# Adding the self-loop of the third graph layer by matmuls with an identity, not by editing the adjacency blocks in SBUF

## What was changed

For pass 3 the saving, the addition and the restoring of the diagonal blocks are taken out, with their two semaphores and all waits on them. In their place `add_self` accumulates the layer 2 states themselves into the open accumulator: four matmuls for each of the 16 rows, each with a state tile (128x64) as the stationary operand and the 128x128 identity as the moving one, into 128 columns of the bank's half that collects layer 2. For rows 4 to 15 it runs behind the first unit of the row; for rows 1, 3 and 2 between two steps of the head, and for row 0 inside the step after them. The addition of layer 1 in pass 1 (`add_one`) stays.

```diff
+            def add_self(bank, half, b):
+
+                pe.wait_ge(*state(2, b))
+                for t in range(TPR):
+                    at = (b * TPR + t) * F
+                    nc.tensor.matmul(half_of(bank, half)[:, t * P:(t + 1) * P], h[0][:, at:at + F], ident[:, :],
+                                     start=False, stop=False)
...
-                            if b == g:
-                                pe.wait_ge(*plus_one(b))
...
-                        elif k == TPR - 1 and b == g:
-                            done.then_inc(diag_used, 1)
...
-                            if b == g:
-                                pe.wait_ge(*restored(b))
...
             head_first(3, FIRST_A[2])
-            head_first(3, FIRST_C[0])
+            add_self(BANK_DOWN[1], 1, 1)
+            add_self(BANK_DOWN[3], 0, 3)
+            add_self(BANK_DOWN[2], 1, 2)
+            head_first(3, FIRST_C[0], behind=lambda: add_self(BANK_DOWN[0], 0, 0))
...
                     if unfinished:
                         finish(2, unfinished.pop())
+                    if i == 0:
+                        add_self(bank, 0, b)
...
                 pe.wait_ge(*diag_arrived(3, b))
-                pe.wait_ge(*plus_one(b))
                 pe.wait_ge(*state(3, b - 1))
-                if b > HEAD:
-                    pe.wait_ge(*restored(b - 1))
...
-            def keep_diag(b):
-                act.wait_ge(*diag_unit_arrived(b))
-                n = ADDED.index(b)
...
-                (three, last), (to_three, to_last) = crossing(diag_unit(b)), kept(b)
-                nc.scalar.copy(to_three, three)
-                nc.scalar.copy(to_last, last).then_inc(diag_kept, 1)
-
-            def restore_diag(b):
...
-                (three, last), (to_three, to_last) = kept(b), crossing(diag_unit(b))
-                nc.scalar.copy(to_three, three)
-                nc.scalar.copy(to_last, last).then_inc(diag_restored, 1)
...
-            def add_one_again(b):
-
-                three, last = crossing(diag_unit(b))
-                dve.wait_ge(*diag_unit_arrived(b))
-                dve.wait_ge(diag_kept, ADDED.index(b) + 1)
                 chain(nc.vector.tensor_tensor(three, three, ident[:, :].unsqueeze(1).to_broadcast([P, 3, P]), ALU.add))
                 nc.vector.tensor_tensor(last, last, ident[:, :], ALU.add).then_inc(diag_plus_one, 1)
```

More of the change, by code:

```diff
@@ L129 @@
 PROLOGUE = (3, 2, 1, 0)
-ADDED = [1, 3, 2, 0] + list(range(HEAD, ROWS))
-USED = [b for b in ADDED if b > 0]
 def gnn_stack(nc, x_in, u_in, stream_in, w1_in, b1_in, w2_in, w3_in, x_out):
@@ L198, in gnn_stack @@
         diag_freed = sem("diag_freed")
-        diag_kept = sem("diag_kept")
-        diag_restored = sem("diag_restored")
         head_done = sem("head_done")
@@ L264, in state @@
             return h_ready, 1 + PROLOGUE.index(b // TPR) if layer == 0 else QUARTERS + rank(layer - 1, b) + 1
[L266 to L286, removed]
         def opened(quad, r):
@@ L472, in _ @@
                     degree_root()
-                if b == 0:
-                    for r in ADDED[:HEAD]:
-                        keep_diag(r)
                 act.wait_ge(*freed((2, b, b + 1)))
@@ L483, in _ @@
             norm_root()
-            for r in ADDED[:HEAD - 1]:
-                restore_diag(r)
             act.wait_ge(head_done, 4 + 2)
@@ L488, in _ @@
             copy_y(1, BANK_DOWN[1], 1)
-            restore_diag(0)
             act.wait_ge(head_done, 4 + 4)
@@ L507, in _ @@
                     copy_hT(3, r)
-                keep_diag(b)
                 if b > HEAD:
@@ L513, in _ @@
                 copy_y(b, BANK_DOWN[b], 0)
-                restore_diag(b)
                 norm_root()
@@ L770, in _ @@
                 pe.wait_ge(*diag_arrived(3, b))
-                pe.wait_ge(*plus_one(b))
                 pe.wait_ge(*state(3, b - 1))
-                if b > HEAD:
-                    pe.wait_ge(*restored(b - 1))
                 for k in range(TPR):
-                    used = mm(bank, 0, 2, b * TPR + k, source_tile(diag_slot(3, b), k), False, False)
+                    mm(bank, 0, 2, b * TPR + k, source_tile(diag_slot(3, b), k), False, False)
                     if b > HEAD:
@@ L779, in _ @@
                                   False, k == TPR - 1)
-                used.then_inc(diag_used, 1)
                 if b > HEAD:
@@ L805, in _ @@
                     pe.wait_ge(y_copied, rank(2, LAST) + 1)
-                    pe.wait_ge(*restored(LAST))
                     bank = BANK_DOWN[LAST]
@@ L958, in add_one @@
             def add_one(b):
-                three, last = crossing(diag_slot(1, b))
+                unit = diag_slot(1, b)
+                three = unit[:, 0:3 * (COLS + P)].rearrange("p (k c) -> p k c", k=3)[:, :, 0:P]
+                last = unit[:, 3 * (COLS + P):UNIT]
                 dve.wait_ge(diag_used, b + 1)
-                chain(nc.vector.tensor_tensor(three, three, ident[:, :].unsqueeze(1).to_broadcast([P, 3, P]), ALU.add))
-                nc.vector.tensor_tensor(last, last, ident[:, :], ALU.add).then_inc(diag_plus_one, 1)
-            def add_one_again(b):
-                three, last = crossing(diag_unit(b))
-                dve.wait_ge(*diag_unit_arrived(b))
-                dve.wait_ge(diag_kept, ADDED.index(b) + 1)
                 chain(nc.vector.tensor_tensor(three, three, ident[:, :].unsqueeze(1).to_broadcast([P, 3, P]), ALU.add))
@@ L1057, in _ @@
                     degrees(2, b)
-            for r in ADDED[:HEAD]:
-                add_one_again(r)
             end_layer_1(0)
@@ L1067, in _ @@
                     take_top(3, r)
-                add_one_again(b)
                 end_layer_2(b)
```

## The computation

```python
h = relu(layernorm(x)); x = x + adj @ dropout(h)                    # layer 0
h = relu(layernorm(x)); x = x + L1(h)  # (adj @ X + X) / deg, concat, W, relu, l2-norm
h = relu(layernorm(x)); x = x + L2(h)                               # layer 2
h = relu(layernorm(x)); x = x + L3(h)  # concat(X, adj @ X / (deg + 1)) @ W.T

def L2(g_data):
    a = g_adj + jnp.eye(n)
    deg = a.sum(axis=1)
    dinv = jnp.where(deg > 0, deg ** (-0.5), 0.0)
    return (dinv[:, None] * a * dinv[None, :]) @ g_data @ W
```

## The kernel as it stood

| what | value |
|---|---|
| median time of 3 runs | 1970.06 us |
| PE busy | 1911.7 us (97%) |
| DVE busy | 894.5 us (45%) |
| ACT busy | 123.2 us (6%) |
| L532 PE acc (ring units) | 1708.0 us, x7744, 595 ns each |
| chain that ended last | PE 88%, DMA 9%, DVE 2% |
| granted TensorE clock | 9 (of 9) in all 40 slices |
| DMA share and rate, 1800 to 1820 us | 1.02, 419 GB/s |
| DMA share and rate, 1820 to 1840 us | 0.70, 257 GB/s |
| DMA share and rate, 1860 to 1880 us | 1.01, 422 GB/s |

### One profiled run, no edit

One profiled execution on the slowest core, in us unless ns is written; L12 is line 12 of the kernel. 1 busy time (PEld: TensorE's weight loads), 2 busy tenths in 40 slices (PEclk: granted clock), 3 DMA queues, 4 the chain that ended last, 5 costly groups with the idle time before them and its releaser, 6 DMA issues.

```text
span 1967.8 us, 22013 instructions
## 1 busy us (share of the span) xinstructions
PE 1911.7 (97%) x9096; PEld 690.0 (35%) x9096; DVE 894.5 (45%) x1130; ACT 123.2 (6%) x307; POOL 11.6 (1%) x29
## 2 busy tenths in 40 slices
PE   5899999999999999999999999999999999999998
PEld 1233333333333333333333333333333333333333
DVE  6365777788888855536455466321111110100221
ACT  0000000000000001100000000111000000000100
POOL 0000000000000000000000000000000000000000
PEclk9999999999999999999999999999999999999999
DMA  9999999998888764776766778496999889999898
GB/s 390 420 421 422 420 422 421 421 408 349 335 336 325 306 273 143 290 309 252 308 252 258 282 294 321 182 373 266 381 373 364 344 297 420 364 357 420 350 423 342
DMA packets 93969, 670.63 MB, mean 341 GB/s; under 512 B 11440, under 2 KB 11440, under 8 KB 12976
## 3 DMA queue, kind: packets, MB, share of 16 engines
q1 hardware_dynamic: 92160, 666.94, 83.8%
q0 software_dynamic: 768, 2.10, 0.3%
q10 hardware_dynamic: 944, 0.20, 0.1%
HBM read 667.09 MB, written 2.10 MB: 340 GB/s over the span
## 4 chain that ended last, share of the span: by engine, by line
PE 88%; DMA 9%; DVE 2%; SPq 0%; issue 0%; ACT 0%; POOL 0%; DVEq 0%
PE acc L532 83%; DMA ring<-stream_in 6%; DMA diag<-stream_in 3%; PE Z L573 3%; PE TOP L613 1%; PE HT_DEG L590 1%; PE HT_DEG L604 1%; SPq L311 0%; DVE h L902 0%; SPq L297 0%; ACT y L368 0%; DVE row_sum L940 0%; DVE row_sum L946 0%; DVE squares L864 0%; DVE centred L862 0%
## 5 line engine op out<-in xcount | busy, mean ns | idle before, releaser
L532 PE MATMUL acc<-ring,h 128*64 128x512 f32 x7744 | 1708.0, 595 | 46.2 <-DMA ring<-stream_in 39.6
L532 PEld LDWEIGHTS acc<-ring,h 128*64 128x64 f32 x7744 | 549.1, 137 | 1102.9 <-issue 1032.0
L940 DVE TENSOR_TENSOR row_sum<-row_sum,ring 128x2048 f32<-128x2048 f32 x190 | 435.6, 2292 | 13.7 <-DMA ring<-stream_in 8.4
L894 DVE TENSOR_TENSOR z_sb<-Z,deg_rsqrt 128x256 f32<-128x256 f32 x16 | 6.8, 425 | 330.5 <-PE Z L573 330.4
L532 PE MATMUL acc<-diag,h 128*64 128x512 f32 x448 | 103.2, 593 | 3.6 <-DMA diag<-stream_in 2.1
L940 DVE TENSOR_TENSOR row_sum<-ring 128x2048 f32<-128x2048 f32 x25 | 57.3, 2293 | 71.9 <-DMA ring<-stream_in 70.0
L573 PEld LDWEIGHTS Z<-below,y 128*128 128x128 f32 x512 | 62.0, 191 | 51.2 <-issue 27.6
L375 ACT COPY y<-acc 64x512 f32<-64x512 f32 x45 | 26.2, 582 | 855.8 <-PE acc L532 814.8
L573 PE MATMUL Z<-below,y 128*128 128x64 f32 x512 | 70.5, 281 | 0.9 <-DVE y L1011 0.9
L532 PEld LDWEIGHTS acc<-diag,h 128*64 128x64 f32 x448 | 33.8, 137 | 67.7 <-issue 63.8
L1002 DVE TENSOR_TENSOR x<-TOP,x 128x256 f32<-128x256 f32 x16 | 6.8, 425 | 102.4 <-PE TOP L613 102.4
(11 more groups left out here) (71 smaller groups left out, 412.7 us busy)
## 6 DMA issues: line engine op xcount, KB each, us to landing
ring<-stream_in SPq DMA_DIRECT2D x604, 1024.0 KB, 10.5
diag<-stream_in SPq DMA_DIRECT2D x28, 1024.0 KB, 10.6
x<-x_in SPq DMA_DIRECT2D x4, 512.0 KB, 7.1
h<-u_in SPq DMA_DIRECT2D x4, 512.0 KB, 8.0
x_out<-x POOLq DMA_DIRECT2D x16, 128.0 KB, 5.5
below<-w_in ACTq DMA_DIRECT2D x6, 16.0 KB, 7.4
above<-w_in ACTq DMA_DIRECT2D x4, 16.0 KB, 6.6
bias<-b_in ACTq DMA_DIRECT2D x1, 32.0 KB, 12.1
```

What stands on the lines that cost most here:

```text
L532: return nc.tensor.matmul(half_of(bank, half), h[layer % 2][:, J * F:(J + 1) * F], moving, start=start, stop=stop)
L940: nc.vector.tensor_tensor(row_sum[:, :], before, slot(key)[:, :], ALU.add).then_inc(unit_summed, 1 if count > 1 else 2)
```

## Forecast, written ahead of the run

TensorE was taken to bound the third pass: 16 insertions x 1.03 = 16.5 us, less 0.5 us of vanished waits, gives 1970.1 + 16.0 = 1986 us, range 1981.5 to 1990 us.

## Measured

Slower: a run takes 0.57% more time than it did.

The changed kernel takes 1981.38 us (median of 5 runs, 1980.59 to 1981.70) against 1970.06 us before: 11.3 us more, a ratio of 1.0057 (95% interval 1.0046 to 1.0068). It is slower, as forecast, but by less than the forecast 16 us, and 0.12 us under the lower bound of the stated range, 1981.5 us. The five runs reach from 0.9 us under that bound to 0.2 us over it. The profiled span grew from 1967.8 to 1979.4 us.

The account below looks back on a forecast made before the run.

Parts of the forecast that it names:

- TensorE bounds the pass, so added matmuls show in full: Third pass: TensorE has few waits from 1215 us on, so time added to it should shift the load stream as well.
- The price of a pass: Added matmuls: passes follow at about 0.11 us, read from TOP's weight loads, so eight passes cost at least 0.86 us.
- Draining and refilling on top: Each insertion: TOP's 0.3 us on top of its passes would make 1.2 us; 1.03 us was taken.
- Sixteen equal insertions: Third pass: 16 insertions of 8 passes, each priced at 1.03 us, 16.5 us in all.
- What the dropped handshakes return: TensorE's waits in the third pass: 0.5 us of vanished waits, at best the 1.6 us with no releaser shown.
- The rival that the insertions hide beside the other half (1968.5 us): Insertions hide beside the other half's matmuls and dropped handshakes return 1.6 us; no chance of its own, faster 0.02.

## Looking back

### Why the prediction was right in direction and wrong in size

The main cause of the slowdown is TensorE's time for the 64 added matmuls. Without them the changed kernel took 1967.9 us in place of 1981.4 us, so they cost 13.5 us. Against that, the removed saving, adding and restoring gave 1.6 us back at one place.

Three terms of the forecast's sum were mis-sized: a surcharge for draining and refilling TensorE, the taking of all 16 insertions as equal, and what the dropped handshakes return. An insertion is the four matmuls that one row's self-loop needs, recorded as eight passes; the head is rows 0 to 3 of the third pass, and the width of the weights (64 or 128) is that of the stationary operand. Delays by row are read from a small product, Z, that ends each row and comes in the same order in both traces: the start of the same Z after less before.

**TensorE bounds the pass, so added matmuls show in full: right.** The delay of the row-ending products grows with every insertion except at row 5, where a wait fell away. It is 11.7 us when the last insertion's row has ended and 11.6 us at the end. The load stream moved along, with its idle stretch: before, the DMA share was 0.70 from 1820 to 1840 us and 1.01 from 1840 to 1860 us; after, it was 0.92 and 0.79. Behind that, where it is saturated (1.01 to 1.02 from 1860 to 1940 us in both), no more than 0.2 us was absorbed.

**The price of a pass: right in number, and in part by luck.** The forecast took about 0.11 us for 128 columns from TOP, a group of four passes with 128-wide weights. Measured for an added pass are 0.108 us, and 0.058 us with 64 columns: halving the columns alone took the kernel to 1975.5 us. But passes with 128-wide weights follow at 0.11 us with 1, 64 and 128 columns alike, so TOP's pace is that of its weight loads. It could not show what 128 columns cost with the 64-wide weights of the added matmuls; the two happen to agree. The Trainium skill, "TensorE: Matmul & The Clock Gate", section "LDWEIGHTS (loading the stationary operand)", has the load time grow with the columns of the weights, P / 1.2 ns, so by estimate 107 ns for 128-wide and 53 ns for 64-wide weights. The trace agrees with the pace for 128-wide weights, 0.11 us; a single load is recorded as longer, 0.19 us at 128 and 0.14 us at 64 columns. For 64-wide weights no run here shows the load's pace by itself.

**Draining and refilling on top: wrong.** The forecast saw about 0.3 us that TOP costs beyond its four passes (0.79 - 4 x 0.108 = 0.36 us), which would make 1.2 us of an insertion, and took 1.03 us, about midway from 0.86 us. Measured were 0.86 us, exactly eight passes. TOP's surcharge fits, for the most part, the change between 64-wide and 128-wide weights, and the added matmuls are 64-wide like the big ones around them. Moved between two 128-wide transposes, the same matmuls made the kernel 3.3 us slower, 0.30 us in each of 11 rows. The twelfth, row 8, stood between a Z, which is 128-wide too, and a transpose from the start and had paid; it lost its 0.30 us when its insertion was moved off. The 0.06 us between TOP's 0.36 us and this 0.30 us stays open. The Trainium skill, "TensorEngine Tiling (Array Packing)", section "Key Properties", says that a change of the tiling mode drains TensorE, where a mere change of tile doesn't. The traces agree as far as times can: 0.30 us for going over and back, 0 for the same width on one half. This step was worth (1.03 - 0.865) x 12 = 2.0 us, less 0.3 us for row 8.

**Sixteen equal insertions: wrong.** The four in the head took 2.36 us, 0.59 us each on average; the forecast had 4 x 1.03 = 4.1 us, 1.8 us too much. They stand close together on different halves of the array and partly overlap: three of them in succession, 24 passes, held up the next unit's first matmul by 1.43 us, where 24 passes in single file would take 2.6 us. That overlap has limits: regrouped in two pairs of opposite halves the four took 2.73 us, not less.

**What the dropped handshakes return: too low.** The forecast said that no wait of TensorE names them, and gave half a microsecond, with the 1.6 us as the best case. All of it came back. The wait had no releaser in the profile, but the timeline had the answer: VectorE's addition ended at 1305.55 us, and TensorE started on that unit at 1305.65 us. Row 5 has two TOPs in only four units, and VectorE's order put the addition behind the second. With the saving and the addition moved up in the old kernel the wait was gone, and it took 1967.9 us, with all ten runs below those of the kernel before. This step was worth 1.1 us.

Together: forecast 16.5 - 0.5 = 16.0 us; measured by the row-ending products 2.36 + 10.38 + 0.30 - 1.62 = 11.4 us; by the medians 11.3 us. The three errors point the same way. With no surcharge and the whole wait back, 16 x 0.86 - 1.6 us, the forecast's own lowest sum was 1982 us; the head's overlap brought the time 1.1 us lower, row 8 put 0.3 us back, and so it fell just under the range.

**The rival that the insertions hide beside the other half (1968.5 us):** it was true for a part of the head, about 1.1 us of 3.5 us, and nowhere else. In rows 4 to 15 all matmuls of an insertion sit on one half, and each insertion pushes what follows back by its full 0.86 us. It does so even between two units that use both halves.

### What to carry to other kernels

Where TensorE is busy 97% of the time, moving an edit of operands from idle engines onto it costs its streamed columns in full: here 64 matmuls of 128 columns cost 13 us and freed 34 us on VectorE and ScalarE, for which TensorE had waited 1.6 us at one place only. With 64-wide weights, price a small group of matmuls by passes times columns; with 128-wide ones count 0.11 us a pass even for a single column. Add the price of a change of width, 0.30 us over and back, only where the group's weights have another width than both neighbours'. Before removing a handshake, look in the timeline at what stands just before each unexplained wait: here the saving and the addition moved up in their engines' order gave the same 1.6 us without any new work.

### What was not expected of the hardware

- A change between 64-wide and 128-wide weights and back costs TensorE 0.30 us (11 rows, 3.3 us in all), while an insertion on one half next to units on both halves at the same width costs nothing beyond its passes (0.86 to 0.88 us).
- Groups of matmuls issued one after the other for different halves overlap, but only partly: 16 passes of 128 columns on two halves took 1.37 us on average of two such pairs, against 0.86 us for 8 passes on one half.
- The pace of passes with 64 columns is 0.058 us with 64-wide weights and 0.11 us with 128-wide ones, and with 128-wide ones it is 0.11 us for 1 and for 128 columns too.
